# A residual add of recurrent layers moved from TensorE's transposes to an accumulating DMA

## The edit

The second transposing pass is gone from `m_turn`. A new piece of GpSimd, `m_res`, waits for the scan of a unit of layers 2 to 4, does one tiny multiplication, and starts a DMA of 512 KB that adds `hs` onto `gh` in SBUF; `m_turn` of those units waits for that DMA instead of the scan. The sort keys of all engines are new; those that the prediction speaks of are shown.

```diff
     "dve": {
-        "A": {"elu": 3.57, "kvp": 3.89, "kvr": (4.08, 4.913), "kv": 5.449, "wp": (5.896, 7.041),
-              "wr": (6.799, 7.643), "rmsa": 8.254, "at1": 9.776, "at": 10.297, "rmsc": 12.963, "x2": 16.839,
-              "bn2": 17.881, "mv2": 18.083, "x3": 21.111, "bn3": 21.577, "mv3": 22.042},
-        "M": {"nb": 2.031, "clip": 2.245, "scan": (2.48, 2.57), "stat": (3.16, 3.221, 3.401, 3.416), "mean": 3.477},
+        "A": {"elu": 3.001, "kvp": 4.005, "kvr": (4.037, 5.112), "kv": 5.715, "wp": (5.799, 6.878),
+              "wr": (6.849, 7.739), "rmsa": 8.492, "at1": 9.722, "at": 10.654, "rmsc": 13.115, "x2": 17.08,
+              "bn2": 17.119, "mv2": 18.672, "x3": 21.424, "bn3": 21.632, "mv3": 22.169},
+        "M": {"nb": 2.113, "clip": 2.198, "scan": (2.221, 2.3), "stat": (3.141, 3.313, 3.406, 3.414), "mean": 3.545},
...
     "pool": {
-        "A": {"kvg": (3.492, 4.172, 4.344, 4.746), "rmsa": 9.253, "rmsb": 9.837, "rmsc": 14.803, "mv2": 18.103,
-              "mv3": 21.573},
-        "M": {"mean": 3.266},
+        "A": {"kvg": (2.929, 3.632, 3.674, 4.026), "rmsa": 8.075, "rmsb": 10.55, "rmsc": 12.948, "mv2": 18.54,
+              "mv3": 22.073},
+        "M": {"mean": 3.407, "res": 1.739},
...
+            def m_res(s, u):
+                if u < CHAINS:
+                    return
+
+                pool.wait_ge(M["scan"].sem, M["scan"].at(s, C * u + C - 1))
+                nc.gpsimd.tensor_tensor(turned[:, :], consts[:, MINUS, 0:1], consts[:, MINUS, 0:1], ALU.mult)
+                pool.dma_start(gh[:, u % 2], hs[:, u % CHAINS], accum_op=ALU.add).then_inc(res.sem, 16)
...
-                pe.wait_ge(M["scan"].sem, M["scan"].at(s, C * u + C - 1))
-                terms = (gh[:, u % 2], hs[:, u % CHAINS])[:1 if u < CHAINS else 2]
+                if u < CHAINS:
+                    pe.wait_ge(M["scan"].sem, M["scan"].at(s, C * u + C - 1))
+                else:
+                    pe.wait_ge(res.sem, res.at(s, u - CHAINS))
                 free(("tu", t), (M["n"], s, NT * u + 2 * t + 1))
                 for j in (2 * t, 2 * t + 1):
                     for c in range(C):
-                        for n, term in enumerate(terms):
-                            last = nc.tensor.matmul(tu[t][:, (j % 2) * D + c * P:(j % 2) * D + (c + 1) * P],
-                                                    term[:, c, j * P:(j + 1) * P], eye[:, :], is_transpose=True,
-                                                    start=n == 0, stop=n == len(terms) - 1)
+                        last = nc.tensor.transpose(tu[t][:, (j % 2) * D + c * P:(j % 2) * D + (c + 1) * P],
+                                                   gh[:, u % 2, c, j * P:(j + 1) * P], eye[:, :])
```

More of the change, by code:

```diff
@@ L94 @@
     "pe": {
[L95 to L102, removed]
+        "A": {"t1": 1.829, "qk": 2.691, "v": 2.844, "t2": 14.098, "w1": 15.519, "w2": 16.394, "t3": 19.869,
+              "ffn": 20.842, "t4": 24.688},
@@ new lines @@
+        "M": {"z": (0.0, 0.804), "h": (0.376, 1.185), "turn": (2.972, 3.113), "back": (4.784, 4.799)},
+        "S": {"fuse": ((32.035, 32.165, 32.244, 32.256), (36.067, 36.264, 36.321, 36.324)),
+              "f_t": ((34.033, 34.647), (46.876, 48.23)),
+              "f_g": ((35.539, 35.726, 37.201, 38.624, 39.576, 39.755, 41.236, 41.536), (48.521, 49.766, 51.322,
+             51.332, 52.233, 54.175, 54.932, 55.19)),
+              "f_o": ((43.48, 44.764, 45.521, 47.491), (56.487, 57.844, 60.061, 60.846))},
@@ L103 @@
     },
     "act": {
[3 rows of a table removed]
[L108 to L112, removed]
[3 rows of a table added]
+              "back": (4.207, 4.213)},
+        "S": {"f_n": ((32.917, 33.047, 33.307, 33.393), (43.754, 44.348, 45.651, 46.045)),
+              "f_t": ((33.406, 34.1), (47.923, 48.103)),
+              "f_g": ((36.832, 37.218, 37.629, 39.274, 39.566, 39.693, 41.857, 42.437), (48.418, 50.865, 51.444,
+             52.585, 53.042, 53.87, 54.795, 55.815))},
@@ L113 @@
     },
     "dve": {
[3 rows of a table removed]
-        "M": {"nb": 2.031, "clip": 2.245, "scan": (2.48, 2.57), "stat": (3.16, 3.221, 3.401, 3.416), "mean": 3.477},
-        "S": {"ln1": (-52.143, -38.456), "x4": ((32.375, 32.76), (36.23, 36.786)), "f_ln": (32.815, 42.877),
-              "out": ((44.574, 45.375, 47.294, 47.888), (58.92, 60.421, 61.074, 63.656))},
[3 rows of a table added]
+        "M": {"nb": 2.113, "clip": 2.198, "scan": (2.221, 2.3), "stat": (3.141, 3.313, 3.406, 3.414), "mean": 3.545},
+        "S": {"ln1": (-51.483, -35.387), "x4": ((32.302, 32.904), (36.199, 36.768)), "f_ln": (32.983, 38.935),
+              "out": ((44.536, 44.911, 46.394, 47.999), (56.9, 59.973, 61.057, 62.976))},
@@ L121 @@
     },
     "pool": {
-        "A": {"kvg": (3.492, 4.172, 4.344, 4.746), "rmsa": 9.253, "rmsb": 9.837, "rmsc": 14.803, "mv2": 18.103,
-              "mv3": 21.573},
-        "M": {"mean": 3.266},
-        "S": {"ln1": (-51.031, -35.161), "keep": (0.582, 2.742, 6.419, 9.75, 14.594, 18.7, 21.73, 26.881),
-              "f_ln": (32.764, 42.781), "xb": (35.618, 45.411)},
+        "A": {"kvg": (2.929, 3.632, 3.674, 4.026), "rmsa": 8.075, "rmsb": 10.55, "rmsc": 12.948, "mv2": 18.54,
+              "mv3": 22.073},
@@ L128 @@
+        "M": {"mean": 3.407, "res": 1.739},
+        "S": {"ln1": (-51.803, -35.703), "keep": (0.834, 2.538, 4.587, 9.192, 14.626, 18.622, 21.813, 24.681),
+              "f_ln": (32.139, 41.604), "xb": (37.029, 46.023)},
     },
@@ L252, in build @@
         xr = sb("xr", NJ, D)
+        turned = sb("turned", 1)
         nT = sb("nT", PAIR, C, T)
@@ L279, in build @@
         pf = [bank("pf0"), bank("pf1")]
+        res = Event(sem("res"), UNITS - CHAINS, 16)
+        res.credit = 0
         ld_x = [Event(sem(f"ld_x{q}"), 1, 16) for q in range(PAIR)]
@@ L464, in _ @@
             run_all(pool, "pool", {"ln1": a_ln1, "kvg": a_kvg, "rmsa": a_rmsa, "rmsb": a_rmsb, "rmsc": a_rmsc, "mv2": a_x2,
-                                   "mv3": a_x3, "keep": m_keep, "mean": m_mean, "f_ln": f_ln, "xb": f_xb})
+                                   "mv3": a_x3, "keep": m_keep, "res": m_res, "mean": m_mean, "f_ln": f_ln, "xb": f_xb})
         @block.scalar
```

## The program it belongs to

```python
def _mingru(x, Wz, bz, Wh, bh):
    z = jax.nn.sigmoid(jnp.einsum('bsi,hi->bsh', x, Wz) + bz)
    h_tilde = jnp.tanh(jnp.einsum('bsi,hi->bsh', x, Wh) + bh)
    a = jnp.clip(1.0 - z, CLAMP_LO, CLAMP_HI)
    return _linear_scan(a, z * h_tilde)

def _stack(x, Wz, bz, Wh, bh, gamma, beta):
    h = x
    for i in range(L):
        h_new = _mingru(h, Wz[i], bz[i], Wh[i], bh[i])
        if i > 0:
            h_new = h_new + h
        h = _layernorm(h_new, gamma, beta)
    return h
```

## Where the time went without the edit

| | |
|---|---|
| time, median of 3 runs | 4668.55 us (4667.64 to 4668.83) |
| the profiled execution's own time | 4666.62 us |
| its span | 4664.8 us |
| busy, share of the span | TensorE 94%, VectorE 92%, GpSimd 70%, ScalarE 66% |
| the chain that ended last, by engine | TensorE 59%, VectorE 24%, issue 11% |
| busy tenths in the last five of 40 equal slices | TensorE 9 9 9 9 8, VectorE 9 5 4 4 2 |
| mean share of the DMA engines | below one tenth after the first slice |

### Its profile

How to read it: one execution, slowest core, us unless ns; L and a number is a source line. 1 busy time by engine, 2 the same in 40 slices (tenths; PEclk the granted TensorE clock), 3 DMA queues, 4 the chain that set the end, 5 groups by cost and what they waited for, 6 DMA issues and landing times.

```text
span 4664.8 us, 68814 instructions
## 1 busy us (share of the span) xinstructions
PE 4396.0 (94%) x18178; PEld 2819.6 (60%) x18178; DVE 4309.7 (92%) x6809; ACT 3076.9 (66%) x5691; POOL 3265.3 (70%) x3620
## 2 busy tenths in 40 slices
PE   2578899999999999999999999999999999999998
PEld 1345566666666666666666666666666666666565
DVE  7999999999999999999999999999999999995442
ACT  1356667676776777677677677767767777775553
POOL 4777777777777777777777777777777778784211
PEclk7679999999999999999999999999999999999999
DMA  2000000000000000000000000000000000000000
GB/s 85 5 5 5 5 10 7 10 10 6 10 11 10 5 11 10 6 10 11 10 6 11 10 6 10 11 10 5 11 10 6 10 11 10 6 5 5 5 5 14
DMA packets 35706, 47.82 MB, mean 10 GB/s; under 512 B 1440, under 2 KB 34336, under 8 KB 34848
## 3 DMA queue, kind: packets, MB, share of 16 engines
q1 hardware_dynamic: 34368, 39.09, 2.5%
q10 hardware_dynamic: 864, 3.35, 0.2%
HBM read 25.66 MB, written 16.78 MB: 9 GB/s over the span
## 4 chain that ended last, share of the span: by engine, by line
PE 59%; DVE 24%; issue 11%; ACT 3%; POOL 2%; DVEq 1%; DMA 0%; ACTq 0%; POOLq 0%; SPq 0%
PE pz L1002 11%; PE ph L1002 11%; PE pf L936 7%; PE pf L1058 7%; PE a L936 7%; PE tu L1021 6%; DVE wv L763 4%; PE tu L936 4%; DVE gh L846 3%; DVE kv L739 3%; PE tu L1032 3%; DVE m_st L853 3%; DVE gh L832 2%; PE a L929 1%; DVE prod L755 1%
## 5 line engine op out<-in xcount | busy, mean ns | idle before, releaser
L413 POOL TENSOR_TENSOR prod_g<-ve,qk 128x512 f32<-128x512 f32 x512 | 953.4, 1890 | 48.6 <-DVE qk L714 28.4
L581 ACT ACTIVATE ga<-pz,bz_half 128x512 f32<-128x512 f32 x512 | 353.0, 689 | 566.0 <-PE pz L1002 562.2
L1002 PE MATMUL pz<-hs,wgru 128*128 128x512 f32 x1536 | 725.9, 595 | 0.0
L1002 PE MATMUL ph<-hs,wgru 128*128 128x512 f32 x1536 | 721.7, 592 | 0.0
L846 DVE TENSOR_TENSOR_SCAN gh<-ga,gh 128x512 f32<-128x512 f32 x512 | 614.9, 1240 | 0.7
L612 ACT ACTIVATE hs<-tu,cols 128x512 f32<-128x512 f32 x512 | 386.0, 778 | 341.1 <-PE tu L1032 330.3
L755 DVE TENSOR_TENSOR prod<-qk,kv 128x2048 f32<-128x2048 f32 x256 | 606.9, 2371 | 3.5
L605 ACT ACTIVATE mn<-tu,m_rs 128x256 f32<-128x256 f32 x1024 | 496.6, 569 | 171.7 <-POOL m_rs L386 171.7
L763 DVE TENSOR_REDUCE wv<-prod 128x128 f32<-128x2048 f32 x256 | 580.5, 2267 | 0.0
L378 POOL TENSOR_TENSOR r<-r,neg_half 128x16 f32<-128x16 f32 (+1 forms) x256 | 515.6, 2014 | 20.0
L832 DVE SCALAR_TENSOR_TENSOR gh<-ga,gh 128x1024 f32<-128x1024 f32 x256 | 432.0, 1688 | 94.4 <-ACT gh L590 85.7
(11 more groups left out here) (118 smaller groups left out, 9296.3 us busy)
## 6 DMA issues: line engine op xcount, KB each, us to landing
xa<-in_x SPq DMA_DIRECT2D x32, 512.0 KB, 3.8
out_x<-xf SPq DMA_DIRECT2D x32, 512.0 KB, 2.9
wgru<-in_wgru SPq DMA_DIRECT2D x1, 4096.0 KB, 23.5
ff<-in_ff ACTq DMA_DIRECT2D x2, 1024.0 KB, 10.6
w12f<-in_w12f ACTq DMA_DIRECT2D x1, 768.0 KB, 6.5
wqkv<-in_wqkv SPq DMA_DIRECT2D x1, 768.0 KB, 13.5
wfuse<-in_wfuse SPq DMA_DIRECT2D x1, 512.0 KB, 22.7
rows<-in_rows ACTq DMA_DIRECT2D x1, 392.0 KB, 3.1
```

The costliest lines, as they stand in the source:

```text
L413: nc.gpsimd.tensor_tensor(first_d[:, d], v_dh[:, d].unsqueeze(2).broadcast_to([P, 2, HD, H]), k_eh.unsqueeze(1).broadcast_to([P, 2, HD, H] ...
L1002: last = nc.tensor.matmul(zh[z][:, :], wgru[:, w, z, i, c * P:(c + 1) * P], src[:, i], start=i == 0, stop=i == C - 1)
```

## Expected

TensorE and VectorE were taken as full in a pair of 268 us. A pair becomes 264 + 14 + 3 - 6 = 275 us; fifteen pairs add 105 us, less 30 at the end: 4750 us, range 4670 to 4920.

## On the chip

The kernel now needs 5.7% more time.

The changed kernel takes 4933.85 us (median; 4931.48 to 4936.19) against 4668.1 us: ratio 1.0571, 95% interval 1.0552 to 1.0589. It is slower by some 266 us, on the forecast side, but above the stated range of 4670 to 4920 us.

The account below looks back on a forecast made before the run.

Parts of the forecast that it names:

- VectorE keeps its work, so TensorE's saving pays little: Steady state: both engines are full and only TensorE loses work, so a pair of 268 us falls by at most 4 us.
- The saving itself: TensorE's second transposing pass: 1536 transposes removed, 353 us in all or 22 us a pair.
- The 30 us at the end: Last four slices, where VectorE has air: the saving can come out there, some 30 us, estimated from a tenth of 353.
- GpSimd grows quiet while VectorE forms its product: VectorE's product takes 1.22 us without GpSimd's work beside it, 2.28 us with it: 6 us a pair back.
- VectorE stands 2.4 us in six units of a pair for the fourth product piece: Odd units: GpSimd's tiny operation, DMA issue and piece take 3.2 us after the scan against VectorE's 0.8: 14 us a pair.
- The transfer adds 3 us a pair: Even units: statistics come about 6.3 us after the scan, VectorE has some 5.8 us of work there: 3 us a pair.
- The sum: Steady state: a pair becomes 264 + 14 + 3 - 6 = 275 us, 7 more than before.
- The two waits: VectorE's added waits: for the fourth product piece, 14 us a pair, and for the transfer, 3 us a pair.

## Afterwards

### Why the direction held and the size did not

The main cause of the measured outcome is the new order of the engines' work, which the forecast took as free, and on top of it the accumulating DMA. With the new keys alone, both transposing passes kept and no DMA, the kernel took 4892 us, 223 us over the kernel before. Taking the second pass out and letting GpSimd wait for the scan gave 60 us back (4831 us), and the DMA added 103 us (4934 us).

Within the order one part was found and removed: a GpSimd add of 128x4 elements in each unit's normalisation (`m_rs<-m_mv,consts`), which the new order holds behind VectorE. What sets this is the place of `bn2`, a short statistics operation of VectorE with a single input. In the kernel before it stood between two operations with two inputs each, `at1` and the large product `wp`; the new keys took it out of there. Built up from the bottom, each line adding one thing to the one above (medians):

| kernel | us | step |
|---|---|---|
| before | 4668 | |
| new order with `bn2` between `at1` and `wp`, no DMA, no piece `m_res` of GpSimd, residual left out | 4734 | +66 |
| and GpSimd's wait for the scan in its order, with the tiny multiplication | 4741 | +7 |
| and the accumulating DMA | 4823 | +82 |
| and `bn2` back in its changed place: the changed kernel | 4934 | +111 |

Taken in the other order, the last two steps are 90 us for the place of `bn2` (4741 to 4831) and 103 us for the DMA (4831 to 4934).

**VectorE keeps its work, so TensorE's saving pays little: right, from a saving read too large.** VectorE was busy 264.0 of 268 us beside TensorE's 264.4, so the forecast allowed at most 4 us a pair and some 30 us at the end of the run. Under the new order, and without any DMA, the kernel with both transposing passes took 4892 us, and the one without the second pass but with GpSimd's wait 4831 us: 60 us. The saving itself was taken as 353 us, the busy time of the row of the `hs` transposes. These alternate with the transposes of `gh`, and their pipelined spans overlap; between the same two kernels TensorE's whole busy time fell from 4451.2 to 4297.4 us, 154 us. The 30 us at the end were not measured apart.

**GpSimd grows quiet while VectorE forms its product, 6 us a pair back: right in size, by another cause.** That product's mean fell from 1688 to 1249 ns, 432.0 to 319.8 us in all, which is 7 us in each of 16 pairs. The forecast put this down to the DMA's piece, at which GpSimd waits. But with the new keys and no such piece the mean was already 1269 ns, and with the piece under the old keys it stayed at 1668 ns. It is the new order that gives it, and that the size fitted is luck.

**VectorE stands 2.4 us in six units of a pair for the fourth product piece, behind the DMA's issue: wrong in size.** This was the largest term, 14 us a pair. The stall is there (1.84 us at one place), but in all VectorE waited 78.3 us for that piece, 4.9 us a pair: 53 waits of 1.5 us in the mean, where the forecast had 96 of 2.4. The DMA instruction holds GpSimd 0.93 us, near the guessed 1 us, and the piece took 1.62 us in the mean rather than 1.9. With the DMA alone taken out the wait was 37.5 us, so the issue makes about half of it. Taking GpSimd's wait and the tiny multiplication out of the kernel that had neither DMA nor long add moved it from 4741 to 4734 us, within the intervals.

**The transfer adds 3 us a pair: about right as a wait of VectorE.** It was priced at the 3.8 us of a load of the same size; it takes 4.6 us to land. The Trainium skill ("DMA: Bandwidth & Descriptors", section "Anatomy of one DMA — SWDGE (gpsimd) path") fits a DMA issued from GpSimd as 2.0 us plus the bytes over 436 GB/s, which for 512 KB is an estimate of 3.2 us. The accumulating transfer here measures more, and the measurement decides. VectorE's wait for the transpose grew from 71.6 to 197.0 us, but the new order had 168.6 us of it without any DMA. With the DMA alone taken out of the changed kernel it was 144.6 us, so the DMA adds 52 us, near the 48 us of 16 pairs (63 us, 219.3 against 156.1, with `bn2` moved back). With the 41 us at the fourth product piece this is most of the 82 to 103 us that the DMA was worth. It holds for the new order alone: with the old keys the same DMA took the kernel to 5409.12 us.

**The sum held only VectorE's own two new waits: this step failed.** It took the new order for granted as a place in which the DMA waits, and put what the order itself does at nothing; measured, that is 223 us, 14 us a pair. The two waits, priced at 17 us a pair, came to 128 us, 8 us a pair. So the direction held and the sum came within 184 us in part by luck, as waits priced too high stood in for an order not priced at all.

What the order does was found in part. It moved one short single-input operation of VectorE, so that three two-input operations run in a row. A GpSimd add of 128x4 elements that starts there lasts 3.9 to 4.0 us, where it had lasted 0.20 to 0.47 us before. That add stands between the statistics and the normalisation of a unit, and in GpSimd's order ahead of the next unit's DMA. ScalarE then waits for the normalisation (416.8 us, 171.7 before), its exponential comes late, and VectorE waits 115.2 us for that, 15.4 before. Moving that one operation back between the others took the add from 412.2 to 91.1 us in all, ScalarE's wait to 253.2 us, VectorE's to 25.8 us, and the kernel from 4934 to 4823 us. The mechanism behind the 3.92 us is read from the timelines (the add ends when the run of three ends, or when the operation ahead of the single-input one does); what the experiment shows is that the place of that operation sets its length and is worth 90 to 111 us.

**What stays open.** Some 66 us of the new order remain with the DMA, GpSimd's wait and the long add all gone and TensorE relieved of the second pass. In that kernel the last multiplication of the normalisation is still held (328.2 us against 187.1 before) and VectorE waits 152.9 us for the transpose, 71.6 before; whether these are the 66 us was not tried. TensorE's mean granted clock is 0.962 there, 0.974 before and 0.959 in the changed kernel, so more of its work runs at the lower level of 1.2 GHz; what this costs was not separated either.

### What to carry to other kernels

Where engines run in fixed orders and two are full, taking work from one of them pays little while the other stays full: here 60 us of 4892 for 154 us of busy time taken off TensorE. A transfer put between two dependent stages needs as much other work between them as it flies: it took 4.6 us here, and the kernel was 741 us slower where the order had no room. When an order is rearranged to make that room, look down the timeline for short GpSimd operations that now begin beside a run of two-input VectorE operations. A single-input one inside the run was worth 90 to 111 us here, though part of the hold then moved to a later operation (183.3 to 392.6 us). A predicted sum should price the reordering itself, not only the operation that moved.

### What the runs showed that was not expected

A 128x4 add of GpSimd was held through three VectorE operations in a row, 3.92 us, not through one; one 0.41 us operation with a single input between them was enough to let it through (0.58 us in the kernel with that operation moved). Such a run does not always hold: in the kernel before, a multiplication of the same size got through between two two-input operations that followed each other at once, after 1.30 us. An accumulating DMA of 512 KB within SBUF held GpSimd 0.93 us and landed 4.6 us after its issue in the median, with single ones at up to 7.3 us whose cause was not sought.
